# Weights of K transposed ahead of x, with the first transfers on two queues

**Trace summary.** One profiled execution on the slowest core, in us unless ns is written; L12 is line 12 of the kernel. 1 busy time (PEld: TensorE's weight loads), 2 busy tenths in 40 slices (PEclk: granted clock), 3 DMA queues, 4 the chain that ended last, 5 costly groups with the idle time before them and its releaser, 6 DMA issues.

```text
span 272.5 us, 3151 instructions
## 1 busy us (share of the span) xinstructions
PE 240.5 (88%) x1242; PEld 192.8 (71%) x1242; DVE 176.3 (65%) x201; ACT 114.5 (42%) x166; POOL 94.1 (35%) x58
## 2 busy tenths in 40 slices
PE   0499597999999999999999465999999968999996
PEld 0487486887888888999999244656666725777775
DVE  3949969992800000399999999973354698797331
ACT  4233055341232324689664534532253318447430
POOL 1018747270050000000725353822813103974550
PEclk9999959999999999999999957599999999999999
DMA  6999941499929994900000799569000002231212
GB/s 192 367 302 290 423 133 1 42 96 97 103 46 101 98 85 72 233 8 0 2 0 0 93 112 105 180 197 241 2 0 2 1 0 67 50 118 38 77 41 77
DMA packets 33983, 27.89 MB, mean 102 GB/s; under 512 B 16144, under 2 KB 26640, under 8 KB 33328
## 3 DMA queue, kind: packets, MB, share of 16 engines
q1 hardware_dynamic: 33968, 27.69, 53.5%
HBM read 17.20 MB, written 2.10 MB: 71 GB/s over the span
## 4 chain that ended last, share of the span: by engine, by line
PE 60%; DVE 29%; issue 5%; ACT 2%; DMA 1%; SPq 0%; POOL 0%; DVEq 0%
PE ps L1025 14%; PE ps L912 11%; PE ps L913 10%; PE ps L914 10%; DVE rmax L799 6%; DVE s L800 6%; PE ps L902 5%; DVE rsum L806 4%; PE ps L1069 3%; DVE xres L842 3%; PE ps L984 2%; DVE stats L683 2%; DVE mv L688 2%; PE ps L890 2%; DVE wm_attn L711 1%
## 5 line engine op out<-in xcount | busy, mean ns | idle before, releaser
L451 POOL TENSOR_TENSOR s<-s,rinv 128x1024 f32<-128x1024 f32 x8 | 22.3, 2784 | 72.8 <-DVE rinv L809 72.8
L984 PE MATMUL ps<-diag,q 128*64 128x128 f32 x256 | 45.5, 555 | 0.0
L984 PEld LDWEIGHTS ps<-diag,q 128*64 128x64 f32 x256 | 44.9, 262 | 0.4 <-issue 0.4
L799 DVE TENSOR_REDUCE rmax<-s 128x32 f32<-128x1024 f32 x8 | 17.6, 2205 | 39.0 <-ACT s L500 39.0
L1025 PE MATMUL ps<-diag,p_t 128*64 128x128 f32 x256 | 37.1, 477 | 0.0
L1025 PEld LDWEIGHTS ps<-diag,p_t 128*64 128x64 f32 x256 | 23.7, 168 | 13.6 <-issue 0.7
L912 PE MATMUL ps<-hT_lo,wA_hi 128*128 128x512 f32 x64 | 26.4, 412 | 1.7 <-issue 1.5
L800 DVE TENSOR_TENSOR s<-s,rmax 128x1024 f32<-128x1024 f32 x8 | 26.2, 3272 | 0.3
L913 PE MATMUL ps<-hT_hi,wA_lo 128*128 128x512 f32 x64 | 25.6, 400 | 0.0
L914 PE MATMUL ps<-hT_hi,wA_hi 128*128 128x512 f32 x64 | 25.4, 397 | 0.0
L500 ACT ACTIVATE s<-ps 128x512 f32<-128x512 f32 x16 | 22.9, 1524 | 4.4 <-PE ps L984 4.4
(11 more groups left out here) (122 smaller groups left out, 468.0 us busy)
## 6 DMA issues: line engine op xcount, KB each, us to landing
wm_rest<-in_L_wmod_dram SPq DMA_DIRECT2D x1, 4096.0 KB, 16.4
x<-_attn_hidden_states_dram SPq DMA_DIRECT2D x8, 256.0 KB, 6.5
wm_attn<-in_L_wmod_dram SPq DMA_DIRECT2D x4, 512.0 KB, 6.1
diag<-k SPq DMA_DIRECT2D x8, 256.0 KB, 12.5
q<-q SPq DMA_DIRECT2D x8, 256.0 KB, 11.5
diag<-v SPq DMA_DIRECT2D x4, 512.0 KB, 13.1
xres<-_attn_hidden_states_dram SPq DMA_DIRECT2D x1, 2048.0 KB, 9.0
out_dram<-xres SPq DMA_DIRECT2D x7, 256.0 KB, 2.0
```

Source lines behind the costliest of these rows:

```text
L451: nc.gpsimd.tensor_tensor(s_rows[:, c], s_rows[:, c], rinv[:, b * RCH:(b + 1) * RCH].unsqueeze(2).to_broadcast([P, RCH, H]), ALU.mult).the ...
L799: link(nc.vector.tensor_reduce(m, s_rows[:, c], AX_X, ALU.max))
L984: ins = nc.tensor.matmul(dst[r, n * SLOT * H:(n + 1) * SLOT * H], q2_g[:, :, g], diag_g[:, :, g], start=True, stop=True)
```

**Timings so far.**

| what | value |
|---|---|
| device time, median of 2 runs | 277.52 us (276.33 to 278.71) |
| profiled execution: its own time | 274.41 us |
| profiled execution: span | 272.5 us |
| TensorE matmuls, busy | 240.5 us (88%) |
| VectorE busy | 176.3 us (65%) |
| ScalarE busy | 114.5 us (42%) |
| GpSimd busy | 94.1 us (35%) |
| chain that ended last: TensorE, VectorE | 60%, 29% |

**Task.**

```python
mod = (_silu(c) @ wmod).reshape(1, 6, 1, -1)      # wmod 512 x 3072
sa, ca, ga, sb, cb, gb = (mod[:, n] for n in range(6))
# ga, gb: magnitude kept at 0.25 or more, sign kept
h = _layernorm(x) * (1 + ca) + sa
q, k, v = h @ wq.T + bq, h @ wk.T + bk, h @ wv.T + bv   # 512 x 512 each
# per token: 32 x 32 scores between heads of 16, softmax, context
x = x + ga * context
h = _layernorm(x) * (1 + cb) + sb
x = x + gb * (h @ kernel + bias + lora(h))
```

**Modification.** The order of `bank_plan` begins with `wk_t`. SyncE issues `wk` first, then waits for the second chunk of `wm_attn` before it issues the second half of x. The first half of x and `wm_attn` are issued by ScalarE, ahead of its first activation. TensorE transposes `wk` before the first half of x. ScalarE copies the four banks of `wk_t` before the square root of the first half; VectorE subtracts from them after it has summed `wm_attn`.

```diff
     # bank_plan
-    uses = [("h_t", i, "a") for i in range(IC)]
+    uses = [("wk_t", i, "v") for i in range(IC)]
+    uses += [("h_t", i, "a") for i in range(IC)]
     uses += [("mod_attn", i, "v") for i in range(2)]
-    uses += [("wk_t", i, "v") for i in range(IC)]
     # SyncE
-            for j in range(NBH):
-                sp.dma_start(xn_v[:, j, :], xr[:, j, :]).then_inc(x_in[j], 16)
-            for c in range(IC):
-                sp.dma_start(wm_attn[:, c, :], wm[:, c, 0:2 * hid]).then_inc(wm_attn_in[c], 16)
             for c in range(IC):
                 sp.dma_start(wk_nat[:, c, :], ...).then_inc(wk_in, 16)
+            sp.wait_ge(wm_attn_in[1], 16)
             for j in range(NBH, NB):
                 sp.dma_start(xn_v[:, j, :], xr[:, j, :]).then_inc(x_in[j], 16)
     # ScalarE
+            for j in range(NBH):
+                act.dma_start(xn_v[:, j, :], xr[:, j, :]).then_inc(x_in[j], 16)
+            for c in range(IC):
+                act.dma_start(wm_attn[:, c, :], wm[:, c, 0:2 * hid]).then_inc(wm_attn_in[c], 16)
             act.wait_ge(cond_in, 16)
             nc.scalar.activation(silu[:, IC:2 * IC], silu[:, 0:IC], ACT.Exp, scale=-1.0).then_inc(exp_c, 1)
...
+            for i in range(IC):
+                take_hi("wk_t", i, wA_hi)
             deviations(0, 0, NBH)
...
                 h_t(i)
-                take_hi("wk_t", i, wA_hi)
     # VectorE, behind modulation(wm_attn) and the masks
+            for i in range(IC):
+                take_lo("wk_t", i, wA_hi, wA_lo)
             mod_columns("mod_attn", 0, 0, IC // 2)
             mod_columns("mod_attn", 1, IC // 2, IC // 2)
             for i in range(IC):
                 take_h_hi(i)
-                take_lo("wk_t", i, wA_hi, wA_lo)
     # TensorE
             pe.wait_ge(ident_made, 1)
+            pe.wait_ge(wk_in, 16 * IC)
+            weight_t("wk_t", wk_nat, range(IC))
             h_t(0)
             ...
                 mod_columns("mod_attn", i, wm_attn, ...)
-            pe.wait_ge(wk_in, 16 * IC)
-            weight_t("wk_t", wk_nat, range(IC))
```

More of the change, by code:

```diff
@@ L500, in empty @@
                 nc.scalar.activation(dst, bank(stage, i) if src is None else src, ACT.Copy).then_inc(act_emptied, 1)
+            xr = x[0].rearrange("(j p) n -> p j n", p=P)
+            wm = wmod.rearrange("(c p) n -> p c n", p=P)
+            for j in range(NBH):
+                act.dma_start(xn_v[:, j, :], xr[:, j, :]).then_inc(x_in[j], 16)
+            for c in range(IC):
+                act.dma_start(wm_attn[:, c, :], wm[:, c, 0:2 * hid]).then_inc(wm_attn_in[c], 16)
             act.wait_ge(cond_in, 16)
```

**Outcome.** The kernel now needs 3.6% more time.

The change makes the kernel slower: 287.57 us, the median of 11 runs (283.36 to 289.19), against 276.65 us, the median of 10 (274.31 to 278.71). The ratio is 1.0362, 95% interval 1.0298 to 1.0426, which is 8.2 to 11.8 us of 276.65. Ratios leave out disturbed executions and medians hold all of them; the profiled execution of the changed kernel, at 290.16 us, was longer than every timed run of it.

The account below looks back on a forecast made before the run. One relay, not one engine, was taken to bound the first 45 us. The square root ends at 8.0 + 3.65 + 0.7 + 1.28 + 0.21 = 13.9 us, 5.7 later; 277.5 + 5.8 = 283.3 us, range 279.5 to 286.5.

Parts of the forecast that it names:

- The direction: Whole kernel: slower, from 277.5 to 283.3 us; chances 0.53 slower, 0.43 within 2%, 0.04 faster.
- the cause: ScalarE empties the transposed weights before the first square root, so the relay waits for the weights to land; 5.7 us later.
- the landing of the weights: Start of the kernel: x and weights, 2.1 MB together, moved by about 8.7 us, the weights perhaps by 8.
- The table load in front of the square root: ScalarE: the exponential now precedes the copies, so a 1.28 us load falls between copies and square root.
- The copies: ScalarE, before the square root: about 0.7 us for the last copy, after 3.65 us of weight transposes on TensorE.
- the 17 us from the square root to the end of GpSimd's subtractions: The relay's stretch behind the square root: 17 us either way, VectorE's moved subtractions giving back what is saved.
- its clearing: GpSimd's 6.98 us behind its subtractions: moves with them, holds up a VectorE row; the second transposes of x move too.
- That nothing behind absorbs the shift: Behind the second transposes of x: the shift reaches the total in full, 277.5 + 5.8 = 283.3 us.
- The wait of TensorE before the second transposes: Kernel before: TensorE's second wait for the relay, from 30.6 to 34.7 us.

**Why the prediction was wrong in size.**

Forecast was 283.3 us, 5.8 us slower, with a range up to 286.5; measured were 287.57 us, some 10 us slower by the ratio 1.0362 (1.0298 to 1.0426). The direction was right, and so was the cause; one term of the sum, the landing of the weights, was far too small.

**The main cause of the measured outcome.** ScalarE takes the square root of the first half of x only behind the four copies of the transposed weights, and the weights land at 13.75 us. The square root moves from 8.03 to 19.21 us, and everything behind it moves with it: the second half of x is transposed 26.42 us after the square root with the change and 26.62 us after it before. With the square root and the normalisation alone put ahead of the copies, the kernel took 280.02 us instead of 287.57, against 276.65 before. With the new order of work but the old transfers, in which the weights land still later, it took 291.68 us. With the new transfers but the old order it took 279.58 us.

**Where the weights land: the step that failed.** I sized the landing of the weights of K by the bytes of x and of these weights at the rate of the first 9 us of the trace, "perhaps 8" us, and they landed at 13.75. Of the 5.5 us by which the square root came later than I worked out (19.41 us at its end against 13.9), this term is all: it was 5.75 us too small, and the other terms together came out 0.2 us shorter than forecast. (My terms add up to 13.84, which I rounded up; the shift then is 5.6 us and not the 5.8 that I added to the time.) With the measured landing the sum gives 288.8 us, 1.3 above the measured median. Three things go into the missed 5.75 us; only the last was measured by itself:

- The rate was read from the wrong stretch. The last slices of the first 9 us of the kernel before, at 410 to 432 GB/s, already held modulation weights. The slices that held the weights of K, from 12 to 15 us of the same row, run at 246 to 262 GB/s. It isn't the length of the rows alone: the second half of x, in rows of the same 2 KB, moved at 373 GB/s in that trace (15.75 to 18 us). What makes these weights the slower load stays open.
- The weights' queue carried no weights up to 4 us: 472 packets without bytes to speak of passed first, those of the condition vector, a load of 2 KB that took 4.1 us to land. No run isolates this part.
- The modulation weights in ScalarE's queue took more than half of what moved from 8 to 12 us: 0.78 MB against 0.48. Put behind the weights of K in the same queue they let these land at 11.82 us, 1.93 us earlier: a third of the 5.75.

The Trainium skill, "DMA: Bandwidth & Descriptors", section "Queues, rings and completion order", says that each transfer engine takes turns between the queues that have work, one packet at a time. The trace agrees: 254 and 253 packets from the two queues between 8 and 12 us.

**The table load in front of the square root.** I forecast that the 1.28 us load would follow the copies, since the exponential now stands ahead of them. It does, from 17.91 to 19.19 us. The Trainium skill, "ScalarE: Activation LUTs", section "Table sets: the hidden batching unit", has cheap functions such as the copy in every table set, and the exponential and the square root in different ones. The trace agrees: four copies ran behind the exponential with no load between them.

**The copies, the 17 us from the square root to the end of GpSimd's subtractions, and its clearing.** All three came out near the forecast. Transposes and copies took 4.0 us from the first transpose (13.88 to 17.89), against 4.35 forecast. From the end of the square root to the end of the subtractions 16.8 us passed (19.41 to 36.23). Two parts cancel in that, as I had said they would: GpSimd's four subtractions took 5.4 us from first to last instead of 6.7, where VectorE no longer subtracts from the transposed weights between its casts, and VectorE's subtractions, 2.5 us, now stand ahead of the modulation columns. GpSimd's clearing of `diag` moved with them, and VectorE's step on the variance of the second half took 6.48 us beside it, to 43.17 us, where the clearing ended at 43.15.

**That nothing behind absorbs the shift.** The timed runs don't contradict it: the 11.0 us at the second transposes lie within the 8.2 to 11.8 us of the ratio. In the profiled execution something is even added. (The wait of TensorE before the second transposes, which I had begin at 30.6 us in the kernel before, began at 30.96; nothing hangs on it.) Behind the second transposes TensorE waits for VectorE's split of the second half into high and low parts, this time 3.6 us instead of 1.5: the transposes took 1.97 us at a granted clock of 1.00 instead of 3.67 at 0.50, so TensorE was done sooner. Windows of the profile after (stretch, its length, busy time and instructions of the five engines, granted clock, DMA share, GB/s):

```profile
52.10:55.70 3.60, 0.00 (x1) 0.00 (x0) 3.60 (x4) 1.29 (x3) 2.07 (x1) 0.82 0.13 5
55.75:61.20 5.45, 5.45 (x13) 4.29 (x14) 5.42 (x6) 0.00 (x0) 5.43 (x2) 0.50 0.12 17
61.20:69.00 7.80, 7.80 (x36) 6.48 (x35) 7.73 (x3) 2.07 (x3) 0.92 (x1) 1.00 1.27 101
```

After that idle stretch the granted clock is 0.50, which is 1.2 of 2.4 GHz, for 5.45 us: 13 matmuls, 0.43 us apart, where at 0.23 us, as they follow each other at 1.00, it would hold some 24. In the kernel before it stayed at 1.00 after 1.5 us of idling, and the first tile of the second half was copied at 48.22 us; now it is copied at 61.24, so the shift has grown from 11.0 to 13.0 us. With the square root put first the same drop shows, behind 3.6 us of idling and for 5.2 us; with the modulation weights behind the weights of K, and with the old transfers, TensorE idled 2.0 us and the clock was then at 0.50 for 3.4 us. With the new transfers alone, where TensorE idled 2.65 us, it stayed at 1.00. Whether every timed run has the drop is open: by the medians the kernel with the square root first and the one with the new transfers alone are only 0.4 us apart.

**What stays open.** The profiled pair shows a shift of 13 us at that place and 15.9 us in the span, while the ratio says about 10. The profiled execution before, 274.41 us, lies 2.2 us under its median, and the one after 2.6 us above its own. Which later stage differs from run to run, these traces can't tell. Nor does a run show why the weights of K move slower than x, or what the condition vector ahead of them costs.

**What to carry to other kernels.**

An engine that works in order turns every early job into a gate: work that is moved ahead on ScalarE "because it is ready soon" must land before the step that the relay waits for, or that step waits for a transfer it doesn't need. Size a landing by the rate at which the same load moves in the trace, with what stands ahead in the queue and what shares the engines, and not by the bytes and the rate of another load. And where one interval stays nearly the same in every variant (here 26 us from the square root to the second transposes), a single start time tells what each variant costs at that place, as long as one looks what is waited for inside the interval too.

**What the runs showed of the hardware.**

- Loads in rows of the same 2 KB moved at different rates in one queue of the kernel before: 256 GB/s with the weights of K, whose rows are read in another order, 373 GB/s with the second half of x. The modulation weights, in rows of 4 KB, moved at 419 GB/s (7 to 9.25 us).
- Behind a load of 2 KB in small packets, 472 of them by 4 us, the queue's next transfer moved no bytes to speak of until then. The small load took 4.1 us to land when a second queue moved x, and 2.2 us in the kernel before.
- VectorE's 128x4 operation waited out both of two clearings that GpSimd ran one behind the other: it was due at 36.69 us, half a microsecond into the first, and ended at 43.17, when the second had ended at 43.15.
